# Choosing experts in single VectorE steps, and row numbers on GpSimd, in an audio tower with mixture-of-experts

## The chip, the cores and the metric

The kernel runs on one core of one Trainium2 chip. The metric is the device time of one execution in microseconds. TensorE is written PE here, VectorE DVE, ScalarE ACT, GpSimd POOL and the DMA-issuing engine SP, as in the profile.

## What is computed

Sixty-four sound samples of 20,000 values go through seven convolutions (128 channels each, strides 5, 2, 2, 2, 2, 2, 2), each followed by a normalisation over channels and a GELU. Each sample leaves 62 tokens. These get one more normalisation and a projection to 192 channels, an attention without softmax, and a feed-forward part in which every token goes to one of four "common" experts. Tokens beyond an expert's capacity go to one of four "unique" experts as well.

```python
for w, g, b, s in zip(conv_ws, ln_gs, ln_bs, strides):
    h = gelu(layernorm(conv1d(h, w, s), g, b))
h = layernorm(h, fln_g, fln_b) @ proj_w + proj_b
h = h + attention(layernorm(h))          # q k^T / 4, then times v; no softmax
pc = softmax(layernorm(h) @ Wsc + bsc)
route_c = argmax(pc)                     # pu, route_u likewise with Wsu
dropped = rank_within_expert(route_c, max(pc)) >= capacity
h = h + ffn(route_c) * scale_c + dropped * ffn(route_u) * scale_u
```

## The kernel before

**Stages.** The program sets up constants, then walks over 32 pairs of samples. Pair 0 and pair 31 are written out, and the 30 between them are turns of a hardware loop. After the loop comes a written-out end (`finish_order`, called the tail below), in which the last convolutions and the attention of five more passes run down. Last comes the feed-forward stage over the tiles of tokens that were sorted by expert.

**A turn.** `UNITS` lists eleven units of convolution work per turn. A unit of layers 1 to 3 makes two output tiles ("slots") with PE products that are called odd, mid, even and second. The even product and the last of the second ones read difference tiles that DVE makes (L1095, `differences`, at the word odd). ACT copies the mid product (L830), DVE adds it to each of the two results (L1103, `add_shared`, at the words even and second), ACT squares them (L845), PE sums the squares over channels (`colsum`, L1542), DVE works out reciprocal roots for six slots at a time (`statistics`, L1058 to L1076, in three pieces of four, four and five instructions), PE spreads them over the partitions into the one bank `ps_r` (`bcast`, L1553), DVE multiplies (L1116, `normalise`) and ACT applies the GELU (L855). A `bcast` may only start when DVE has normalised the slot before, since there is one bank, and when the statistics of its slot are complete.

**The table EXTRA.** `order()` writes the work of a turn as one list, which every engine walks through, each taking its own words. The table `EXTRA` says at which unit and at which of its places (first, early, half, even, mid, late, last) the small words stand: `c` colsums, `n` statistics pieces, `a` attention steps 0 to 9, `x` layer norm halves, `z`, `y`, `s`, `b`, `w` the preparation of the next pair's first layer, and, before the change, `r` (route) and `q` (place). All engines issue in order, so a word's place decides what queues behind it on each engine that takes part.

**Routing.** Attention step 7 transposes the normalised tokens (PE L1566) and copies them (ACT L816, DVE L1001). Step 8 gives the logits (PE L1594, L1595; DVE L1005 adds the bias). `route` makes `best`, `order_of`, `first` and `hot` in five DVE instructions (L1018 to L1023), each waiting for the one before through the helper `link`. Step 9 counts tokens per expert on PE (L1591, L1592) from `hot`, and DVE makes `spot` and `tally` (L1008, L1009). `place_rows` turns these into the row number `dest_c` of each token (L1030 to L1032). On POOL, `weights` (L727 to L739) works out the softmax weights from `lg` and `best` with powers, and then issues the indirect DMA that scatters the tokens to their rows (L748). POOL also makes the reciprocal root for the tokens' layer norms (`token_rstd`, L712). DVE applies it in `layernorm` (L968, L970). POOL's order is: `token_rstd` of step 6, `token_rstd` of step 0 of the next pair, then `weights` and the scatter; in the tail, `weights` and the scatter of one pass stand in front of `token_rstd` of the next pass.

## Time and profile before

| | us |
|---|---|
| median of 3 runs (2631.85 to 2639.3) | 2633.26 |
| the profiled execution | 2636.15 |
| its span, first to last instruction | 2634.3 |
| PE busy in the span | 2345.0 |
| DVE busy | 1740.9 |
| ACT busy | 1393.0 |
| POOL busy | 368.5 |

The span is 1.85 us shorter than the profiled execution itself, which lies outside all instructions. The loop with its written-out first and last turn covers the span from about 120 to 2127 us, the tail goes to about 2291 us, and the feed-forward stage to the end. A busy share of PE near 90% says that PE has the most work. What a moved step is worth is read from the short times in which PE stands and from what ended them.

### The profile page before, as it was taken

How to read it: one execution, taken by the hardware profiler on the slowest of the kernel's cores; microseconds unless marked ns; L12 is line 12 of the kernel's file. 1: busy time of each engine (PE TensorE's matmuls, PEld its weight loads, DVE VectorE, ACT ScalarE, POOL GpSimd, SP SyncE). 2: the span in 40 equal slices, each digit the busy share in tenths (PEclk: the TensorE clock that was granted, in tenths of full speed). 3: DMA queues.
4: the chain of work that ended last, by engine and by line, in shares of the span. 5: the costliest groups of instructions: out<-in, count | busy, mean ns of one | idle time of the engine just before them, and what ended most of it. 6: DMA issues, size and time to landing. Idle time of an engine off the chain costs nothing.

```text
span 2634.3 us, 56351 instructions
## 1 busy us (share of the span) xinstructions
PE 2345.0 (89%) x16084; PEld 1319.7 (50%) x16085; DVE 1740.9 (66%) x4511; ACT 1393.0 (53%) x2652; POOL 368.5 (14%) x592
## 2 busy tenths in 40 slices
PE   3999999999999999999999999999999966488998
PEld 1444444444444444444444444444444433378998
DVE  2677777777777777777777777777777765355222
ACT  1565566556566556566565566566556642022333
POOL 2000001000000001000000000000000112113544
PEclk8999999999999999999999999999999987589999
DMA  5000000000000000000000000000000011145764
GB/s 128 18 18 17 17 17 20 20 20 20 20 20 20 20 20 20 20 20 20 20 20 20 20 20 20 20 20 20 20 20 20 4 42 54 32 142 158 213 203 132
DMA packets 86637, 111.33 MB, mean 42 GB/s; under 512 B 32794, under 2 KB 75397, under 8 KB 86464
## 3 DMA queue, kind: packets, MB, share of 16 engines
q1 hardware_dynamic: 78688, 97.62, 12.6%
q0 software_dynamic: 7904, 13.17, 1.4%
q8 instruction: 21, 0.34, 0.1%
q14 instruction: 24, 0.20, 0.0%
HBM read 71.86 MB, written 44.07 MB: 44 GB/s over the span
## 4 chain that ended last, share of the span: by engine, by line
PE 54%; DVE 25%; issue 12%; ACT 6%; DVEq 2%; DMA 1%; SPq 1%; POOL 1%; ACTq 0%; POOLq 0%
PE ps_y L1476 17%; PE ps_c L1476 10%; PE ps_v L1542 3%; DVE pool L1116 3%; PE ps_r L1553 3%; DVE pool L1095 3%; PE ps_c L1465 3%; PE ps_r L1705 2%; PE ps_c L1705 2%; PE ps_w L1692 2%; ACT pool L845 2%; PE ps_y L1692 1%; DVE pool L1103 1%; DVE pool L1075 1%; PE ps_a L1573 1%
## 5 line engine op out<-in xcount | busy, mean ns | idle before, releaser
L1476 PE MATMUL ps_y<-pool 128*128 128x500 f32 x1816 | 904.9, 601 | 5.3 <-DVE pool L1095 3.7
L845 ACT ACTIVATE pool<-pool 128x500 f32<-128x500 f32 (+2 forms) x592 | 338.5, 572 | 446.5 <-DVE pool L1103 348.8
L855 ACT ACTIVATE pool<-pool,aff_sb 128x500 f32<-128x500 f32 (+2 forms) x557 | 429.0, 770 | 154.1 <-DVE pool L1116 154.0
L1116 DVE TENSOR_TENSOR pool<-pool,ps_r 128x500 f32<-128x500 f32 (+2 forms) x592 | 360.1, 608 | 176.5 <-PE ps_r L1553 168.7
L1103 DVE TENSOR_TENSOR pool<-ps_y,pool 128x500 f32<-128x500 f32 x454 | 307.4, 677 | 201.8 <-PE ps_y L1476 95.0
L1476 PE MATMUL ps_c<-pool 128*128 128x500 f32 (+2 forms) x1004 | 419.5, 523 | 10.3 <-ACT pool L839 4.1
L1476 PEld LDWEIGHTS ps_y<-pool 128*128 128x128 f32 x1816 | 302.2, 190 | 222.7 <-issue 184.4
L1553 PEld LDWEIGHTS ps_r<-parts,select_sb 128*128 128x128 bf16 x2368 | 150.4, 100 | 396.5 <-issue 285.8
L1553 PE MATMUL ps_r<-parts,select_sb 128*128 128x125 bf16 (+2 forms) x2368 | 219.5, 214 | 117.2 <-DVE pool L1116 79.6
L712 POOL TENSOR_TENSOR trs<-tv,mhalf 128x1 f32<-128x1 f32 x72 | 40.7, 566 | 1971.4 <-DVE tv L964 1971.3
L1095 DVE TENSOR_TENSOR pool<-pool 128x500 f32<-128x500 f32 x454 | 286.3, 672 | 12.8 <-ACT pool L823 12.8
L1476 PEld LDWEIGHTS ps_c<-pool 128*128 128x128 f32 x1004 | 169.6, 196 | 132.1 <-issue 61.9
L1542 PE MATMUL ps_v<-pool,mean_sb 128*32 128x125 f32 (+2 forms) x4736 | 195.0, 267 | 23.6 <-ACT pool L845 23.6
L1542 PEld LDWEIGHTS ps_v<-pool,mean_sb 128*32 128x32 f32 x4736 | 101.0, 109 | 186.4 <-issue 113.2
L823 ACT ACTIVATE pool<-ps_c,aff_sb 128x500 f32<-128x500 f32 x128 | 97.8, 764 | 179.3 <-PE ps_w L1465 179.3
L823 ACT ACTIVATE pool<-ps_w,aff_sb 128x500 f32<-128x500 f32 x256 | 182.3, 769 | 0.0
L830 ACT ACTIVATE pool<-ps_c 128x500 f32<-128x500 f32 x227 | 132.1, 582 | 92.6 <-PE ps_c L1476 92.6
L1465 PE MATMUL ps_c<-pool 32*128 32x500 f32 x256 | 144.4, 644 | 10.2 <-ACT pool L823 8.6
L1465 PE MATMUL ps_w<-pool 32*128 32x500 f32 x512 | 145.4, 645 | 0.0
L1465 PE MATMUL ps_a<-pool 32*128 32x500 f32 x256 | 144.6, 645 | 0.0
L895 ACT ACTIVATE pool<-ps_w,pool 128x128 f32<-128x128 f32 x186 | 51.3, 375 | 129.0 <-PE ps_w L1696 129.0
L895 ACT ACTIVATE pool<-ps_y,pool 128x128 f32<-128x128 f32 x186 | 51.3, 375 | 109.7 <-PE ps_y L1696 109.7
(246 smaller groups left out, 3080.2 us busy)
## 6 DMA issues: line engine op xcount, KB each, us to landing
pool<-in_w SPq DMA_DIRECT2D x62, 579.0 KB
xc_dram<-rows SPq DMA_DIRECT2D x128, 193.0 KB, 2.9
pool<-in_xt SPq DMA_DIRECT2D x480, 19.5 KB
pool<-xc_dram SPq DMA_DIRECT2D x34, 193.0 KB
pool<-in_w SPq DMA_DIRECT2D x8, 576.0 KB, 7.8
xu_dram<-rows SPq DMA_DIRECT2D x14, 194.0 KB, 5.0
pool<-xu_dram SPq DMA_DIRECT2D x28, 97.0 KB
pool<-xc_dram SPq DMA_DIRECT2D x34, 64.0 KB
```

The lines of the kernel that those rows point to most:

```text
L823: nc.scalar.activation(act0[:, r, :, 0:Q], act_in, ACT.Gelu, bias=aff_sb[:, 1, 0:1], scale=aff_sb[:, 0, 0:1]).then_inc(l0_gelu, 1)
L830: nc.scalar.activation(shared, ps_c[:, 0:N], ACT.Identity).then_inc(c_done, 1)
L845: nc.scalar.activation(sq[:, k % 2, 0:n], ycp[:, k % YCOPIES, 0:n], ACT.Square).then_inc(sq_done, 1)
L855: nc.scalar.activation(dst, src, ACT.Identity if layer == 7 else ACT.Gelu, bias=aff_sb[:, 1, layer:layer + 1], scale=aff_sb[:, 0, layer:la ...
L1095: nc.vector.tensor_tensor(wide(diff[:, at_d, a, :]), tile(layer, 2 * t + 4 * a), tile(layer, 2 * t + 2), ALU.subtract).then_inc(diff_ready, 1)
L1103: nc.vector.tensor_tensor(ycp[:, k % YCOPIES, :], ps_y[:, 0 if first else 1, 0:N], shared, ALU.add).then_inc(added, 1)
L1116: nc.vector.tensor_tensor(nrm[:, k % 2, 0:n], ycp[:, k % YCOPIES, 0:n], ps_r[:, 0:n], ALU.mult).then_inc(norm_done, 1)
L1465: last = mm(l0_banks[q][:, 0:N], w0r[rows, j % 2, :], xnorm[rows, h, :], start=True, stop=True)
L1476: return mm(wide(bank), w, rows, start=start, stop=stop)
L1542: last = mm(ps_v[QUAD * j:QUAD * (j + 1), cols], mean_sb[:, hot:hot + QUAD], sq[:, k % 2, j * w:(j + 1) * w], start=(place_in == 0 or at_o ...
L1553: last = mm(ps_r[:, j * w:(j + 1) * w], select_sb[:, j * BATCH + row, :], parts[:, batch % NB, cols], start=True, stop=True)
L1705: last = mm(out_banks[k][:, 0:C2], hid[k][:, f, :], w2_all[:, bass.ds(e * (FC * C2) + f * C2, C2)], start=(f == 0), stop=(f == FC - 1))
```

## The change

- `route` is cut into five steps, the words `r0` to `r4`, which stand at different places of units 5 and 6. Each waits at its start for the step before it, and not at its end. The logits' addition (step 8) no longer waits for itself.
- `place_rows` leaves DVE. POOL does it in five instructions, each waiting for the one before, and in front of `weights`. The reduction over four experts becomes two additions, and a copy turns the sum into an integer. `weights` has no waits of its own on `best` and `hot` any more: it comes behind `place_rows`, which waits for step 9's `spot` on DVE. The scatter no longer waits for DVE's `dest_ready`.
- The table EXTRA is laid out anew: `zmm`, two colsums, attention steps 5, 7, 8, 0 and 1, both `x` words and two statistics pieces stand elsewhere.
- In the tail the five steps of `route` follow each other as before, and `place_rows` on POOL comes in at step 9 there too.

```diff
+PICKS = 5
@@
-EXTRA = {0: {"early": "a4", "late": "c-2 c-1"},
-         1: {"mid": "n-0 n-1 c0 c1"},
-         2: {"early": "z n-2", "half": "y c2", "late": "a5", "last": "c3 c4 s a6"},
-         3: {"late": "c5"},
-         4: {"last": "x6"},
-         5: {"early": "c6 n00 c7 n01 a7", "even": "a8", "mid": "r", "last": "c8"},
-         6: {"early": "n02 a9 c9 q", "mid": "a0 b w c10"},
-         7: {"mid": "x0", "late": "c11"},
-         8: {"half": "a1", "mid": "n10 n11 c12 c13 a2", "late": "n12"},
-         9: {"late": "a3", "last": "c14"},
-         10: {"first": "c15"}}
+         1: {"mid": "c0 n-0 n-1 c1", "late": "z c2 n-2 a5"},
+         2: {"early": "y", "last": "c3 s c4"},
+         3: {"first": "a6"},
+         4: {"first": "x6 c5", "mid": "a7"},
+         5: {"early": "c6 c7", "half": "n00 n01 a8", "even": "r0 r1", "mid": "r2", "late": "r3"},
+         6: {"first": "r4", "early": "c8 n02 a9", "mid": "b w c9 c10 a0 x0"},
+         7: {"last": "c11"},
+         8: {"first": "c12", "early": "a1", "mid": "n10 n11 n12 c13 a2"},
+         9: {"mid": "a3", "last": "c14 c15"},
+         10: {}}
@@
+            def place_rows(n):
+
+                pool_e.wait_ge(dve_seq, n * ATT_LINKS + LINK0 + (LINKS_AT[9] + 1))
+                then(nc.gpsimd.tensor_tensor(spot[:], spot[:], hot[:, 0:NE], ALU.mult))
+                then(nc.gpsimd.tensor_tensor(spot[:, 0:2], spot[:, 0:2], spot[:, 2:4], ALU.add))
+                then(nc.gpsimd.tensor_tensor(spot_sum[:], spot[:, 0:1], spot[:, 1:2], ALU.add))
+                then(nc.gpsimd.tensor_tensor(spot_sum[:], spot_sum[:], padding, ALU.add))
+                then(nc.gpsimd.tensor_copy(dest_c[:, n:n + 1], spot_sum[:]))
@@ weights
-                pool_e.wait_ge(dve_seq, n * ATT_LINKS + LINK0 + (LINKS_AT[8] + 2))
-                pool_e.wait_ge(att_sb, n * ATT + 8 + 2)
-                    pool_e.wait_ge(dest_ready, n + 1)
@@ POOL, in the turns and in the tail
+                    place_rows(i - 1)
                     weights(i - 1)
@@ DVE, step 8
-                    link(nc.vector.tensor_tensor(lg[:], ps_a[:, 0:2 * NE], br_sb[:], ALU.add), base)
+                    nc.vector.tensor_tensor(lg[:], ps_a[:, 0:2 * NE], br_sb[:], ALU.add).then_inc(dve_seq, 1)
@@ DVE
-            def place_rows(i):
-
-                links[0] = LINK0 + LINKS_AT[9] + 1
-                base = i * ATT_LINKS
-                link(nc.vector.tensor_tensor(spot[:], spot[:], hot[:, 0:NE], ALU.mult), base)
-                link(nc.vector.tensor_reduce(spot_sum[:], spot[:], AX_X, ALU.add), base)
-                nc.vector.tensor_scalar(dest_c[:, bass.ds(i, 1)], spot_sum[:], padding, None, ALU.add).then_inc(dest_ready, 1)
```

**DVE in a turn, units 5 and 6.** The names: `lg` logits, `best` to `hot` the choice, L1103 or L1109 the additions for slots 8 and 9, L1116 or L1122 the normalisations of slots 0 and 1, `pool<-pool 128x500 x2` the differences for slot 10. Before:

```order
L1001 COPY rows<-pool 128x192
...
L1103 TENSOR_TENSOR pool<-ps_y,pool 128x500
...
L1005 TENSOR_TENSOR lg<-ps_a,br_sb 128x8
...
L1116 TENSOR_TENSOR pool<-pool,ps_r 128x500
L1018 TENSOR_REDUCE best<-lg 128x2
...
L1019 TENSOR_TENSOR order_of<-lg,best 128x8
...
L1021 TENSOR_TENSOR order_of<-order_of,basis_sb 128x8
...
L1022 TENSOR_REDUCE first<-order_of 128x2
...
L1023 TENSOR_TENSOR hot<-order_of,first 128x8
...
L1103 TENSOR_TENSOR pool<-ps_y,pool 128x500
```

After:

```order
L1012 TENSOR_TENSOR lg<-ps_a,br_sb 128x8
...
L1109 TENSOR_TENSOR pool<-ps_y,pool 128x500
...
L1027 TENSOR_REDUCE best<-lg 128x2
...
L1029 TENSOR_TENSOR order_of<-lg,best 128x8
...
L1122 TENSOR_TENSOR pool<-pool,ps_r 128x500
...
L1032 TENSOR_TENSOR order_of<-order_of,basis_sb 128x8
...
L1109 TENSOR_TENSOR pool<-ps_y,pool 128x500
...
L1034 TENSOR_REDUCE first<-order_of 128x2
...
L1122 TENSOR_TENSOR pool<-pool,ps_r 128x500
...
L1036 TENSOR_TENSOR hot<-order_of,first 128x8
...
L1101 TENSOR_TENSOR pool<-pool 128x500 x2
```

The block of five small instructions between the normalisation of slot 0 and the addition for slot 9 is spread over five places, the copy of step 7 has gone to a place further ahead, and the logits' addition stands in front of slot 8's.

**PE in a turn, units 5 and 6,** from slot 8's even product on. `ps_v` rows are colsums, `ps_r` rows bcasts (slots 1 and 2), `wr_sb` rows step 8, `hot` rows step 9, `nout` step 0. Before:

```order
L1594 MATMUL ps_a<-wr_sb,pool 128x8
...
L1553 MATMUL ps_r<-parts,select_sb 128x125 x4
L1542 MATMUL ps_v<-pool,mean_sb 32x125 x4
L1476 MATMUL ps_y<-pool 128x500
L1591 MATMUL ps_a<-hot,tri_h 128x4
L1592 MATMUL ps_a<-hot,ones_h 128x4
L1542 MATMUL ps_v<-pool,mean_sb 32x125 x4
L1476 MATMUL ps_c<-pool 128x500
L1476 MATMUL ps_y<-pool 128x500
L1553 MATMUL ps_r<-parts,select_sb 128x125 x4
L1563 MATMUL ps_a<-pool,nout 128x192
```

After:

```order
L1555 MATMUL ps_r<-parts,select_sb 128x125 x4
L1478 MATMUL ps_y<-pool 128x500
L1544 MATMUL ps_v<-pool,mean_sb 32x125 x4
L1593 MATMUL ps_a<-hot,tri_h 128x4
L1594 MATMUL ps_a<-hot,ones_h 128x4
L1478 MATMUL ps_c<-pool 128x500
L1478 MATMUL ps_y<-pool 128x500
L1555 MATMUL ps_r<-parts,select_sb 128x125 x4
L1544 MATMUL ps_v<-pool,mean_sb 32x125 x8
L1565 MATMUL ps_a<-pool,nout 128x192
```

The odd product of slot 10 now stands ahead of the first colsum, and the colsum of slot 9 has moved behind the bcast of slot 2, next to that of slot 10.

**DVE at the end of the change's reach, unit 8 (slots 14 and 15).** Before, the words `n12` stand behind slot 15's addition:

```order
L1066 TENSOR_TENSOR pool<-pool 128x125
...
L1103 TENSOR_TENSOR pool<-ps_y,pool 128x500
L1070 SCALAR_TENSOR_TENSOR high<-pool 128x125
L1071 SCALAR_TENSOR_TENSOR pool<-pool 128x125
```

After, in front of it:

```order
L1072 TENSOR_TENSOR pool<-pool 128x125
...
L1076 SCALAR_TENSOR_TENSOR high<-pool 128x125
L1077 SCALAR_TENSOR_TENSOR pool<-pool 128x125
...
L1082 SCALAR_TENSOR_TENSOR parts<-second,partm_sb,pool 128x125
L1106 REGISTER_ALU
L1109 TENSOR_TENSOR pool<-ps_y,pool 128x500
```

The statistics' last piece and the addition for slot 15 have changed places. The same was done in unit 1 with the piece `n-2`.

## Rows read from the trace of the kernel before

**Rows 1.** The waits in all turns, 120 to 2127 us: engine, line, releaser: total, times, longest.

```profile
PE ps_r L1553 <- DVE pool L1116: 69.2, 62, 2.5
PE ps_r L1553 <- DVE parts L1076: 33.0, 62, 0.9
PE ps_v L1542 <- ACT pool L845: 21.3, 62, 1.2
```

**Rows 2.** Timeline of one turn, PE: start, us, what, [idle before <- releaser].

```profile
1305.69 0.39 PE L1553 MATMUL ps_r<-parts,select_sb 128*128 128x125 bf16 x4 [0.58 <-DVE parts L1076]
...
1321.19 0.39 PE L1553 MATMUL ps_r<-parts,select_sb 128*128 128x125 bf16 x4 [0.57 <-DVE pool L1116]
...
1326.19 0.39 PE L1553 MATMUL ps_r<-parts,select_sb 128*128 128x125 bf16 x4 [0.48 <-DVE parts L1076]
...
1347.78 0.40 PE L1553 MATMUL ps_r<-parts,select_sb 128*128 128x125 bf16 x4 [1.64 <-DVE pool L1116]
...
1370.17 0.39 PE L1553 MATMUL ps_r<-parts,select_sb 128*128 128x125 bf16 x4 [0.58 <-DVE parts L1076]
```

**Rows 3.** Timeline of the same turn, DVE, units 5 and 6.

```profile
1319.32 0.26 DVE L1001 COPY rows<-pool 128x192 f32 x1 [0.23 <-DVE pool L1066]
...
1320.18 0.15 DVE L1005 TENSOR_TENSOR lg<-ps_a,br_sb 128x8 f32<-128x8 f32 x1
1320.46 0.67 DVE L1116 TENSOR_TENSOR pool<-pool,ps_r 128x500 f32<-128x500 f32 x1
1321.05 0.15 DVE L1018 TENSOR_REDUCE best<-lg 128x2 f32<-128x8 f32 x1
...
1322.03 0.68 DVE L1103 TENSOR_TENSOR pool<-ps_y,pool 128x500 f32<-128x500 f32 x1
...
1326.42 0.15 DVE L1030 TENSOR_TENSOR spot<-spot,hot 128x4 f32<-128x4 f32 x1
...
1327.17 0.68 DVE L1103 TENSOR_TENSOR pool<-ps_y,pool 128x500 f32<-128x500 f32 x1
```

**Rows 4.** The same, DVE, units 6 to 8.

```profile
1330.89 0.68 DVE L1103 TENSOR_TENSOR pool<-ps_y,pool 128x500 f32<-128x500 f32 x1 [0.28 <-PE ps_y L1476]
...
1336.34 0.54 DVE L968 TENSOR_SCALAR pool<-pool,mv,trs 128x192 f32<-128x192 f32 x1
...
1341.53 0.68 DVE L1103 TENSOR_TENSOR pool<-ps_y,pool 128x500 f32<-128x500 f32 x1 [1.01 <-ACT pool L830]
...
1347.44 0.28 DVE L1116 TENSOR_TENSOR pool<-pool,ps_r 128x124 f32<-128x124 f32 x1
```

**Rows 5.** Line 1095, all its instructions: count, ns min/median/max, first and last start.

```profile
L1095 DVE TENSOR_TENSOR pool<-pool x454: 664/672/680, 57.1 to 2179.8; 128x500 f32<-128x500 f32 x152
```

**Rows 6.** Timeline of the tail, POOL, fourth of five passes.

```profile
2256.27 0.20 POOL L727 TENSOR_TENSOR power<-lg,best 128x8 f32<-128x8 f32 x1 [3.13 <-DVE best L1018]
...
2258.27 0.20 POOL L730 TENSOR_TENSOR half_sum<-power 128x4 f32<-128x4 f32 x1
2258.55 0.19 POOL L731 TENSOR_TENSOR prob<-half_sum 128x2 f32<-128x2 f32 x1
...
2262.88 0.58 POOL L712 TENSOR_TENSOR trs<-tv,mhalf 128x1 f32<-128x1 f32 x1
```

**Rows 7.** Timeline of the tail, DVE: passes one, three and four.

```profile
2168.02 0.38 DVE L968 TENSOR_SCALAR pool<-pool,mv,trs 128x192 f32<-128x192 f32 x1 [3.52 <-POOL trs L712]
...
2235.28 0.38 DVE L968 TENSOR_SCALAR pool<-pool,mv,trs 128x192 f32<-128x192 f32 x1 [1.16 <-POOL trs L712]
...
2257.29 0.16 DVE L1008 TENSOR_TENSOR spot<-ps_a,tally 128x4 f32<-128x4 f32 x1 [0.30 <-PE ps_a L1592]
...
2263.50 0.38 DVE L968 TENSOR_SCALAR pool<-pool,mv,trs 128x192 f32<-128x192 f32 x1 [3.54 <-POOL trs L712]
```

**Rows 8.** Timeline at the tail's end: SP's first loads of token rows, PE's first transpose.

```profile
2293.99 0.33 SPq L661 DMA_DIRECT2D pool<-xc_dram  x1
...
2299.53 0.45 PE L1680 MATMUL ps_v<-id_sb,pool 128*128 128x128 f32 x1 [14.18 <-DMA pool<-xc_dram]
```

More of the change, by code:

```diff
@@ L151, in extra @@
             what, arg = KINDS[word[0]], word[1:]
-            before = what == "colsum" and arg[0:1] == "-" or what in ("att", "ln") and int(arg) >= LATE_ATT or what in ROUTING
+            before = what == "colsum" and arg[0:1] == "-" or what in ("att", "ln") and int(arg) >= LATE_ATT or what == "route"
             if before and first or what in PREP and not with_next:
@@ L214, in att @@
             out.append(("ln", (n, k)))
-        if k in (8, 9):
-            out.append((ROUTING[k - 8], (n, k)))
+        if k == 8:
+            out.extend(("route", (n, x)) for x in range(PICKS))
     def all_of(batch):
@@ L764, in _ @@
                 elif what == "att" and k[1] == 9:
+                    place_rows(PAIRS - 1 + k[0])
                     weights(PAIRS - 1 + k[0])
@@ L1011, in attention, with route @@
                 last.then_inc(att_sb, 1)
[L1013 to L1015 removed]
+            def route(i, piece):
+                links[0] = LINK0 + LINKS_AT[8] + 1 + piece
                 base = i * ATT_LINKS
                 lg_by, order_by, hot_by = [a[:].rearrange("p (u e) -> p u e", u=2) for a in (lg, order_of, hot)]
[L1018 to L1024 removed]
@@ L1034, in _ @@
+                last.then_inc(*((att_sb, 1) if piece == PICKS - 1 else (dve_seq, 1)))
             stt, ts, tt = nc.vector.scalar_tensor_tensor, nc.vector.tensor_scalar, nc.vector.tensor_tensor
@@ L1131, in body @@
                     elif what == "route":
-                        route(i - 1)
-                    elif what == "place":
-                        place_rows(i - 1)
+                        route(i - 1, k)
                     elif what == "ln":
@@ L1157, in _ @@
                 elif what == "route":
-                    route(PAIRS - 1 + k[0])
-                elif what == "place":
-                    place_rows(PAIRS - 1 + k[0])
+                    route(PAIRS - 1 + k[0], k[1])
                 elif what == "ln":
```

28 lines of the change are left out of this document (15 added, 13 removed).

## The prediction

> **What bounds the kernel now.** I read the waits over all turns first, then the timeline of one turn on PE, then on DVE, and last the tail on POOL. The reader should see three things. First, a turn lasts 64.48 us (1370.17 less 1305.69, the same instruction in two turns [rows 2]), and PE works in nearly all of it. What can be won is only what PE stands. Over the 31 turns PE stands 69.2 us because DVE has not yet normalised the slot before, 33.0 us because the statistics are not there, and 21.3 us for ACT's squares [rows 1]. That is 123.5 us, or 4.0 us a turn: the ceiling. Second, these waits stand at four bcasts and two colsums. In the turn shown the bcasts wait 0.58, 0.57, 0.48 and 1.64 us [rows 2]. Behind three of the four is a chain of DVE instructions, so that moving a wait on DVE only helps if the chain gets shorter or starts earlier. Third, in the tail there is little work left beside one attention pass, and POOL is on the path: DVE waits 3.52, 1.16 and 3.54 us for POOL's reciprocal root, which is queued behind `weights` and the scatter [rows 7].
>
> **The change, unit 1 and 2.** The piece n-2 moves in front of the differences for slot 4, so the statistics are ready more than 1 us before the bcast at 1305.69 asks, and its 0.58 us [rows 2] go. What is late next: the differences and the products now stand behind that piece on DVE, and PE reaches the even product of slot 4 and the bcast after next a little before DVE has finished for them. I estimate that 0.3 us come back there. Step 7 on PE now stands in front of the colsum that opens the next statistics and takes another 0.2. What reaches unit 5 is 0.1 us. Its bounds are 0 and 0.58.
>
> **Units 5 and 6.** Here DVE's chain runs from 1319.32 to the bcast at 1326.19, where PE waits for `parts` [rows 2, 3]. Taken out of the chain are the copy of step 7, 0.26 us, and the wait of the logits' addition for itself: this one took 0.28 us to the next start (1320.18 to 1320.46) where an instruction of 0.15 us with nobody waiting would take about 0.14 [rows 3]. Together 0.40 us. The five steps of route took 0.98 us as a block (1321.05 to 1322.03), 0.20 each [rows 3]. Alone between large instructions each still costs its 0.15 to 0.20, so spreading them costs or gives nothing in this chain. It brings the addition for slot 9 about 0.8 us ahead and `hot` about as much back; PE's step 9 is still reached at about the time that `hot` is there, with 0.1 us to wait. The wait of 0.57 at the bcast of slot 1 [rows 2] stays and even grows to some 0.9, since PE comes earlier there and the normalisation of slot 0 does not. So the bcast of slot 2 comes 0.1 + 0.4 = 0.5 us earlier.
>
> **place_rows** on DVE took 0.75 us (1326.42 to 1327.17) [rows 3]. It stands behind `parts`, so it is not in that chain. Without it slot 10 is added 1.25 us earlier, and of that only the square for slot 10 and its colsum profit: one of the two ACT waits a turn (21.3 us over 62 times, 0.34 each [rows 1]) goes. Against it, slot 9's colsum now stands behind the bcast instead of hiding in front of one that had to wait. Net 0.2 us. Sum at the first-layer group of unit 6: 0.7 us.
>
> **Units 7 and 8.** The largest wait, 1.64 us, is the bcast at 1347.78 for the normalisation at 1347.44 [rows 2, 4]. That chain starts with ACT's copy L830, for which the addition at 1341.53 waited 1.01 us [rows 4], and it goes over that addition, a normalisation, the statistics' three pieces and the addition for slot 15. Putting the third piece ahead of the addition changes the order of the same instructions, not their sum, and the wait's releaser remains. The chain starts 0.7 us earlier because PE does, and the moved colsum of slot 11 and ACT's copy of step 1, now ahead of L830, about cancel. So the whole turn becomes 0.7 us shorter, with some 3.3 us of PE's waits left. A bound on each side: 0.3 (only half of the chain's 0.40 and nothing of the rest) and 1.1 (all of the 0.58 survives too). Over 31 turns: 31 x 0.7 = **21.7 us won**, 9 to 34.
>
> **The tail.** Five passes run step 9, `weights` and the scatter. Before, `weights` started at `best`: 2256.27. Now POOL waits for `spot`, 2257.29 + 0.16, and about 0.08 more for the signal, 2257.53, and then does five instructions with a wait each. The nearest row is the pair at 2258.27 and 2258.55, 0.28 us from start to start [rows 6, 7]. Five make 1.40, so `weights` starts at 2258.93, 2.66 us later. The copy to an integer has no row on POOL; I price it like the others, and bound the five by 1.0 (0.20 each, without the waits) and 2.3 us (the copy like L712's 0.58 [rows 6] and half a microsecond of hold-ups more). The root at 2262.88 comes later by the same 2.66, since POOL has no gap between. In passes one, three and four DVE and with it PE wait for that root [rows 7], and all that follows is in order behind it: 3 x 2.66 = 8.0 us. In pass two, by the same timeline, POOL has over 1 us to spare after it. After pass five the scatter lands later by 2.66, and SP's load of token rows at 2293.99 with it, but PE's wait of 14.18 us until 2299.53 [rows 8] is largely for this load behind over 1 MB of expert weights, so I take 0.5 of 0 to 2.7. `place_rows` leaving DVE gives nothing in the tail, as PE already goes on at `tally`. **Lost: 8.5 us**, 7 to 14.
>
> **Sum.** 2636.15 - 21.7 + 8.5 = 2623.0 against the profiled execution, which lies 2.9 us above the median. Against the median: 2633.26 - 13.2 = **2620.1 us**, own range 2606 to 2636.
>
> **Rivals.**
>
> *The loop's gain is taken back (20%).* The wait at slot 1's bcast or the one at slot 8's takes all of it. For it: three of the four waits are chains through DVE, whose total hardly falls in the places that count. Against: 0.40 us really leave the chain in front of slot 2. Then 2633.26 + 8.5 = 2642.
>
> *More than one wait falls (10%).* If the 1.64 us at slot 8 halve as well, since the third statistics piece is done 0.6 us earlier, the turn gains 1.5: 46.5 - 8.5 = 38, 2595 us. Against: the bcast of slot 8 waits for slot 7's normalisation, which is as late as before in that chain.
>
> *Slower: DVE waits for POOL in unit 6 (9%).* The layer norm of step 0 now stands right behind the instruction whose root POOL has to make (0.58 [rows 6] and signals) and ahead of slot 11's addition, which before started at 1330.89 [rows 4]. This place costs DVE 0.7 of waiting and about 0.8 for the two instructions (L968 0.54 [rows 4] and its partner). The addition then comes no earlier than before, and the differences for slot 12 are ready about 0.1 us before PE asks. From the point at which this margin is gone, each 0.1 us more on DVE is 0.1 on PE. If the chain is 0.8 us longer than I make it, this costs 0.8 less the 0.1 and overtakes the gain: the turn ends 0.3 longer after what L1095, L830 and the first-layer group hand on, 9 us, with the tail 2651.
>
> *Slower: POOL holds DVE up (4%).* POOL has five more instructions of about 0.20 us a turn. If each held one of DVE's up for its whole length, DVE would lose 1.0 a turn, and with 0.7 won, 31 x 0.3 + 8.5 = 18: 2651 us. Against: L1095 reads two tiles in SBUF and runs beside POOL's powers in every turn, yet its 454 instructions all took 664 to 680 ns [rows 5]. Only L968 was 0.54 instead of 0.38 [rows 4, 7], once a turn.
> The Trainium skill, in "SBUF — State Buffer", section "SBUF: two separate sides", says that GpSimd and a VectorE instruction with two SBUF inputs hold a shared port exclusively, for the whole instruction. By that rule this rival could come true; the rows on L1095 do not show it on DVE's side.
>
> **Chances.** Forecast 57%, the rivals 20, 10, 9 and 4%. A measurement here can tell about 0.3%, 7.9 us, from no change: the borders are 2625.4 and 2641.2. The forecast lies below the lower one in three of four cases (0.43), with the second rival 0.53 faster. Half of the first rival and both slower ones make 0.22. The rest, 0.25, is no change. The range must reach the first rival, and leaves out most of the second and the slower two: 2602 to 2644.
>
> **What would show it.** In the new profile a turn should last 63.8 us. The bcast of slot -4 should wait no more, the one of slot 1 about 0.9, slot 2 about 0.5, slot 8 still about 1.5, and the colsum waits for ACT should nearly be gone. POOL should do the five new instructions in about 1.4 us, and in the tail DVE's waits for POOL's root should read about 6.2, 3.8 and 6.2 us. The prediction is wrong if the turn stays at 64.4, if the wait of slot 8 shrinks by over 0.5, or if DVE's additions behind step 0 start late enough for PE's even products to wait for L1095.

## The result and the profile after

The changed kernel takes 2604.67 us (median of 4 runs, 2602.08 to 2606.93), the kernel before, run beside it, 2632.56 us. The ratio is 0.989, 95% interval 0.9868 to 0.9913: 27.9 us faster, where 13.2 were forecast. The time lies 1.3 us below the forecast's own range (2606 to 2636) and inside the wider one that also holds the first rival (2602 to 2644). The sign was right; the size forecast was less than half of what came.

Two lengths carry this section. The **loop** is the time from the first to the last start of the products on DVE (L957 after, L950 before), 31 turns. The **rest** is the span less the loop: head, tail and feed-forward stage.

| | before | after |
|---|---|---|
| span of the profiled execution, us | 2634.3 | 2601.2 |
| loop, us | 1982.3 | 1942.0 |
| plain turns: mean, number | 64.46, 20 | 63.28, 24 |
| long turns: mean, number | 65.67, 9 | 64.41, 5 |
| rest, us | 652.0 | 659.2 |

(The first two turns are of other lengths and stand outside the two lines on turns.) The loop gave 40.3 us, not 21.7: 29 x 1.18 = 34.2 by the plain turn, and 9 x 1.21 - 5 x 1.13 = 5.2 because fewer turns are long. The rest lost 7.2 us, where 8.5 were forecast.

PE's waits in the turns, 120 to 2087 us, answer to [rows 1]: engine, line, releaser, total, times, longest.

```profile
PE ps_r L1555 <- DVE pool L1122: 70.3, 63, 2.8
PE ps_r L1555 <- DVE parts L1082: 19.7, 31, 0.7
PE ps_c L1478 <- ACT pool L846: 3.9, 25, 0.2
PE ps_y L1478 <- DVE pool L1101: 2.1, 2, 1.4
PE ps_v L1544 <- ACT pool L852: 0.8, 1, 0.8
```

The wait for the statistics stands once a turn now, not twice, and the colsum's wait for ACT's square (21.3 us in 62 waits before) is down to one of 0.8 us. The wait for the normalisation is what it was. PE's timeline of one turn answers to [rows 2], from the bcast of slot -4 to that of slot 8.

```profile
1276.30 0.38 PE L1555 MATMUL ps_r<-parts,select_sb 128*128 128x125 bf16 x4
...
1294.11 0.39 PE L1555 MATMUL ps_r<-parts,select_sb 128*128 128x125 bf16 x4 [0.54 <-DVE pool L1122]
...
1298.49 0.39 PE L1555 MATMUL ps_r<-parts,select_sb 128*128 128x125 bf16 x4 [0.64 <-DVE parts L1082]
...
1319.88 0.40 PE L1555 MATMUL ps_r<-parts,select_sb 128*128 128x125 bf16 x4 [1.67 <-DVE pool L1122]
```

Slot -4's bcast, the first row, waits no more. Slot 1 waits 0.54 (0.9 forecast), slot 2 waits 0.64 (0.5), slot 8 waits 1.67 (1.5). DVE's timeline in unit 5 answers to [rows 3]:

```profile
1292.16 0.17 DVE L1012 TENSOR_TENSOR lg<-ps_a,br_sb 128x8 f32<-128x8 f32 x1 [0.19 <-DVE pool L1072]
1292.43 0.68 DVE L1109 TENSOR_TENSOR pool<-ps_y,pool 128x500 f32<-128x500 f32 x1
1293.02 0.15 DVE L1027 TENSOR_REDUCE best<-lg 128x2 f32<-128x8 f32 x1
1293.21 0.17 DVE L1029 TENSOR_TENSOR order_of<-lg,best 128x8 f32<-128x8 f32 x1
1293.38 0.68 DVE L1122 TENSOR_TENSOR pool<-pool,ps_r 128x500 f32<-128x500 f32 x1
1293.97 0.16 DVE L1032 TENSOR_TENSOR order_of<-order_of,basis_sb 128x8 f32<-128x8 f32 x1
1294.19 0.68 DVE L1109 TENSOR_TENSOR pool<-ps_y,pool 128x500 f32<-128x500 f32 x1
1294.78 0.15 DVE L1034 TENSOR_REDUCE first<-order_of 128x2 f32<-128x8 f32 x1
1294.85 0.67 DVE L1122 TENSOR_TENSOR pool<-pool,ps_r 128x500 f32<-128x500 f32 x1
1295.43 0.16 DVE L1036 TENSOR_TENSOR hot<-order_of,first 128x8 bf16<-128x8 f32 x1
1295.51 1.26 DVE L1101 TENSOR_TENSOR pool<-pool 128x500 f32<-128x500 f32 x2
```

From the start of each step of `route` to the start of what follows are 0.19, 0.17, 0.22, 0.07 and 0.08 us, 0.73 in all; as a block they took 0.98 [rows 3]. The distance depends on what follows: 0.07 and 0.08 where L1122 comes behind L1034 and L1101 behind L1036, so that the large instruction starts before the small one has ended; but 0.17 where L1122 comes behind L1029, and 0.22 where L1109 comes behind L1032. The addition of the logits, with L1109 behind it, still holds 0.27 us (1292.16 to 1292.43).

The tail: POOL's timeline in the first pass answers to [rows 6], DVE's in the fourth to [rows 7], and PE's at its end to [rows 8].

```profile
2120.86 0.20 POOL L724 TENSOR_TENSOR spot<-spot,hot 128x4 f32<-128x4 f32 x1 [16.82 <-DVE spot L1015]
...
2121.93 0.18 POOL L728 CAST dest_c<-spot_sum 128x1 uint32<-128x1 f32 x1
2122.19 0.20 POOL L734 TENSOR_TENSOR power<-lg,best 128x8 f32<-128x8 f32 x1
```

```profile
2225.81 0.38 DVE L975 TENSOR_SCALAR pool<-pool,mv,trs 128x192 f32<-128x192 f32 x1 [6.15 <-POOL trs L711]
```

```profile
2263.81 0.45 PE L1682 MATMUL ps_v<-id_sb,pool 128*128 128x128 f32 x1 [16.17 <-DMA pool<-xc_dram]
```

The five instructions take 1.33 us (2120.86 to 2122.19). DVE's waits for the root are 6.14, 4.29 and 6.15 us in passes one, three and four (6.2, 3.8 and 6.2 forecast). The last transpose waits 2.0 us longer than before, not 0.5.

### The profile page after: what moved, and what is told of

Same layout as the page of the kernel before. It is cut to its first block and busy times, and to the rows that moved or that the text cites. A ratio compares the mean times of both kernels' runs of the same rounds, so it can differ in the third digit from the quotient of the medians.

```text
span 2601.2 us, 56325 instructions
## 1 busy us (share of the span) xinstructions
PE 2327.7 (89%) x16084; PEld 1303.8 (50%) x16085; DVE 1724.8 (66%) x4403; ACT 1397.4 (54%) x2652; POOL 399.5 (15%) x772
## 5 line engine op out<-in xcount | busy, mean ns | idle before, releaser
L1122 DVE TENSOR_TENSOR pool<-pool,ps_r 128x500 f32<-128x500 f32 (+2 forms) x592 | 359.8, 608 | 147.4 <-PE ps_r L1555 141.1
L1109 DVE TENSOR_TENSOR pool<-ps_y,pool 128x500 f32<-128x500 f32 x454 | 307.2, 677 | 222.9 <-PE ps_y L1478 154.1
L1478 PE MATMUL ps_c<-pool 128*128 128x500 f32 (+2 forms) x1004 | 411.9, 514 | 13.5 <-ACT pool L846 4.9
L1101 DVE TENSOR_TENSOR pool<-pool 128x500 f32<-128x500 f32 x454 | 286.5, 672 | 12.8 <-ACT pool L830 12.8
L1544 PE MATMUL ps_v<-pool,mean_sb 128*32 128x125 f32 (+2 forms) x4736 | 201.3, 267 | 3.4 <-ACT pool L852 3.4
```

Source lines behind the costliest of these rows:

```text
L1101: nc.vector.tensor_tensor(wide(diff[:, at_d, a, :]), tile(layer, 2 * t + 4 * a), tile(layer, 2 * t + 2), ALU.subtract).then_inc(diff_ready, 1)
L1109: nc.vector.tensor_tensor(ycp[:, k % YCOPIES, :], ps_y[:, 0 if first else 1, 0:N], shared, ALU.add).then_inc(added, 1)
L1122: nc.vector.tensor_tensor(nrm[:, k % 2, 0:n], ycp[:, k % YCOPIES, 0:n], ps_r[:, 0:n], ALU.mult).then_inc(norm_done, 1)
L1478: return mm(wide(bank), w, rows, start=start, stop=stop)
L1544: last = mm(ps_v[QUAD * j:QUAD * (j + 1), cols], mean_sb[:, hot:hot + QUAD], sq[:, k % 2, j * w:(j + 1) * w], start=(place_in == 0 or at_o ...
```

## The experiments

**Theory.** The parts are each worth more on PE's path than the forecast gave them: units 1 and 2 some 0.45 us a turn, the five single steps some 0.3, `place_rows` leaving DVE some 0.6, against some 12 us in the tail. **Rival,** the forecast's own reading: 0.1, nothing and 0.2 us, and the surplus comes from somewhere else, the long turns above all. Two runs serve each part, one that takes it out of the changed kernel and one that puts it alone into the kernel before. The readings are collected in a table behind them.

**e1_block:** the steps of `route` in one block.

```diff
-         5: {"early": "c6 c7", "half": "n00 n01 a8", "even": "r0 r1", "mid": "r2", "late": "r3"},
-         6: {"first": "r4", "early": "c8 n02 a9", "mid": "b w c9 c10 a0 x0"},
+         5: {"early": "c6 c7", "half": "n00 n01 a8", "mid": "r0 r1 r2 r3 r4"},
+         6: {"early": "c8 n02 a9", "mid": "b w c9 c10 a0 x0"},
```

> The changed kernel with the five steps of route in one block again, where they stood before (unit 5, mid). Theory A, the prediction's reading: a step costs 0.15 to 0.20 us wherever it stands, so the block changes nothing: a turn stays at 63.27 us, the time within 3 us of the changed kernel's 2604.7. Theory B: a step between large instructions is partly covered by its neighbours' ends and starts (in the trace of after, five steps take 0.72 us where the block took 0.98), and PE's wait for the statistics in front of slot 2's bcast grows from 0.64 by about 0.25: a turn of 63.5 us, the time 2612 to 2613, and more low-clock turns are possible on top.

Measured 2613.16 us, ratio to the kernel before 0.9927 (0.991 to 0.9943); the plain turn is 63.54. Theory B. PE's waits of this kernel, 120 to 2087 us:

```profile
PE ps_r L1555 <- DVE parts L1082: 35.4, 31, 1.1
```

It is the wait of slot 2's bcast: 1.14 us a turn in place of 0.64, twice the growth that theory B named. Slot 1's falls to about 0.2 us from 0.54, as `best` and `order_of` no longer stand in front of its normalisation. The turn is 0.26 us longer, and the block takes 0.98 us where the spread steps take 0.73.

**e6_before_split:** the counterpart, in the kernel before (its table, `place_rows` on DVE). The logits' addition has after's form here too and does not wait for itself.

```diff
-         5: {"early": "c6 n00 c7 n01 a7", "even": "a8", "mid": "r", "last": "c8"},
-         6: {"early": "n02 a9 c9 q", "mid": "a0 b w c10"},
+         5: {"early": "c6 n00 c7 n01 a7", "even": "a8 r0 r1", "mid": "r2", "late": "r3", "last": "c8"},
+         6: {"first": "r4", "early": "n02 a9 c9 q", "mid": "a0 b w c10"},
```

> The kernel before with one thing changed: the five steps of route stand singly at the five places that after has them, place_rows stays on DVE. Theory A, the prediction's reading (spreading is free): no change, a turn of 64.47 us, 2633. Theory B (the block's 0.98 us shrinks to 0.72 by overlap, seen as 0.27 us a turn in the changed kernel): a turn of 64.2 us, 8 us faster, 2625.

Measured 2621.58 us, ratio 0.9954 (0.9937 to 0.997); the plain turn is 64.12, 0.34 below before. Theory B, even a little more than it said.

**e4_old_units12:** the changed kernel with the old units 1 and 2.

```diff
-         1: {"mid": "c0 n-0 n-1 c1", "late": "z c2 n-2 a5"},
-         2: {"early": "y", "last": "c3 s c4"},
+         1: {"mid": "n-0 n-1 c0 c1"},
+         2: {"early": "z n-2", "half": "y c2", "late": "a5", "last": "c3 c4 s"},
```

> The changed kernel with units 1 and 2 of before's table (statistics of slot -4 behind the differences, step 7's and slot's 6 places as now). Theory A, the prediction's term: units 1 and 2 bring 0.1 us a turn: 3 us slower, 2608. Theory B: the whole 0.57 us of the wait at slot -4's bcast were saved and nearly nothing came back (the trace of after shows 0.4 to 0.6 us at this place and the next): a turn of 63.7 to 63.9 us, 13 to 18 us slower, 2618 to 2623.

Measured 2617.51 us, ratio 0.9942 (0.9923 to 0.9961); the plain turn is 63.74, 0.46 above after. Theory B by the turn, just under its range by the time. The 0.1 of theory A has 0.2 for the place of step 7 in it, which is no part of this edit: for what the edit does, the prediction's terms give 0.58 - 0.3 = 0.28.

**e5_new_units12:** the new units 1 and 2 in the kernel before.

```diff
-         1: {"mid": "n-0 n-1 c0 c1"},
-         2: {"early": "z n-2", "half": "y c2", "late": "a5", "last": "c3 c4 s a6"},
+         1: {"mid": "c0 n-0 n-1 c1", "late": "z c2 n-2 a5"},
+         2: {"early": "y", "last": "c3 s c4 a6"},
```

> The kernel before with units 1 and 2 of after's table, everything else as before. Theory A, the prediction's term (0.1 us a turn): a turn of 64.35 us, 3 us faster than before, 2630. Theory B, by the run with the old units 1 and 2 in the changed kernel (0.47 us a turn): a turn of 64.0 us and 14.5 us faster, 2619. If the saved time is swallowed by the next wait here (slot 1 and 2 bcasts, which in this kernel still have the long DVE chain behind them), it is A, and the 0.47 exists only together with the shorter chain.

Measured 2615.67 us, ratio 0.9927 (0.9899 to 0.9954); the plain turn is 64.03, 0.43 below before. Theory B: this edit of two lines of the table needs none of the others. Of the 17.6 us between the medians, the plain turns are 12.5 (29 x 0.43); the rest is three long turns fewer and a shorter rest in the profiled execution, which are not shown to be the edit's.

**e2_rows_on_dve:** `place_rows` back on DVE, in the loop and in the tail.

```diff
-         6: {"first": "r4", "early": "c8 n02 a9", "mid": "b w c9 c10 a0 x0"},
+         6: {"first": "r4", "early": "c8 n02 a9 q", "mid": "b w c9 c10 a0 x0"},
...
+            def place_rows(i):
+                dve.wait_ge(dve_seq, i * ATT_LINKS + LINK0 + LINKS_AT[9] + 1)
+                nc.vector.tensor_tensor(spot[:], spot[:], hot[:, 0:NE], ALU.mult).then_inc(place_seq, 1)
...
-                    place_rows(i - 1)
                     weights(i - 1)
```

> The changed kernel with place_rows back on DVE, in the loop (unit 6, after the addition for slot 10) and in the tail. Theory A (the prediction's terms): 0.2 us a turn are lost, 6 us, and the tail wins back what GpSimd's chain cost, 5.5 to 8.5 us: 2602 to 2605. Theory B: what made the two waits of colsums for ACT go (about 0.39 us a turn more than forecast) is that DVE is 0.75 us shorter in this place, so up to 0.5 us a turn is lost, the waits for ACT's squares come back, and the time is 2611 to 2616.

Measured 2615.48 us, ratio 0.9933 (0.9916 to 0.9949). The plain turn is 63.91, 0.63 above after, and ten turns are long; the rest is 12.2 us shorter. Theory B, in both of its halves. PE's waits of this kernel in the turns:

```profile
PE ps_r L1573 <- DVE parts L1096: 19.8, 31, 0.7
PE ps_v L1562 <- ACT pool L857: 17.3, 31, 1.3
```

The wait for the statistics is the same as in after; the one for ACT's square is back, once a turn and some 0.54 us each, most of the 0.63 us that the turn lost. One of them:

```profile
1314.96 0.42 PE L1562 MATMUL ps_v<-pool,mean_sb 128*32 128x125 f32 x8 [0.54 <-ACT pool L857]
```

**e10_before_pool:** `place_rows` on GpSimd in the kernel before, `route` a block, the rest of the table as before. The logits' addition has after's form here too.

```diff
-         6: {"early": "n02 a9 c9 q", "mid": "a0 b w c10"},
+         6: {"early": "n02 a9 c9", "mid": "a0 b w c10"},
...
                 if i:
+                    place_rows(i - 1)
                     weights(i - 1)
```

> The kernel before with one thing changed: place_rows stands on GpSimd, in the loop and in the tail; route stays a block, and the rest of the table is before's. Theory A, the prediction's terms: place_rows leaving DVE is worth 0.2 us a turn or less, 6 us, and the tail loses 8.5: 2636. Theory B (in the changed kernel its return to DVE cost 0.63 us a turn, and the tail's share was 12): 0.6 us a turn, 18 us, won, 10 lost: 2625, with PE's waits for ACT's squares nearly gone. Theory C: the 0.63 is worth so much only with the other steps laid out anew: a turn of 64.2 to 64.3, 2636 to 2639.

Measured 2631.14 us (ten runs, 2626.05 to 2638.41), ratio 0.9988 (0.9977 to 1.0). The plain turn is 63.87, 0.59 below before, as theory B says of the loop; but the time is not 2625. The profiled execution, 2637.9 us and one of the longest two of the ten, has 11 long turns and a rest of 668.2 us, 16.2 more than before. So this part alone brings 17 us in the plain turns (29 x 0.59) and gives nearly all of it back in the tail: neither of A and C, and B without its sum.

**e3_tail_on_dve:** `place_rows` on GpSimd in the loop only, on DVE in the tail.

```diff
-                    place_rows(PAIRS - 1 + k[0])
-                    weights(PAIRS - 1 + k[0])
+                    weights(PAIRS - 1 + k[0], alone=True)
...
+                elif what == "place":
+                    place_rows(PAIRS - 1 + k[0])
```

> The changed kernel, with place_rows on DVE in the tail alone; the loop stays as it is. Theory A: GpSimd's five instructions are on the path in three passes and behind the last scatter, and the tail becomes 5.5 to 8.5 us shorter: 2596 to 2599. Theory B: part of it comes back by the clock of TensorE in the passes, which was granted higher after the longer waits: 1 to 3 us, 2602 to 2604. The loop's turn must stay at 63.27 us by both.

Measured 2592.86 us, ratio 0.9847 (0.9831 to 0.9863): 11.8 us below after, with the loop as it was (63.28). More than theory A and against B. From one step 9 on PE (the count from `hot`) to the next, and from the last of them to the first transpose of the feed-forward stage, the passes take:

| us | pass 1 to 3 | 3 to 4 | 4 to 5 | 5 to the transpose | sum |
|---|---|---|---|---|---|
| before | 67.25 | 28.22 | 28.09 | 14.40 | 137.96 |
| after | 65.53 | 30.85 | 30.69 | 16.38 | 143.45 |
| e3 | 63.43 | 27.15 | 26.73 | 14.11 | 131.42 |

After and e3 differ only in where `place_rows` stands: 12.0 us. But before and e3 both have it on DVE, and e3 is 6.5 us shorter. So there is something else in this figure, and the windows show it: 10 us of the third pass, from its first transposes on, in before, in after and in e3 (columns: the stretch; its length; busy us and count of PE, PEld, DVE, ACT and POOL; granted clock; DMA).

```profile
2236.00:2246.00 10.00, 7.98 (x28) 5.79 (x28) 4.94 (x17) 2.07 (x6) 0.00 (x0) 0.50 0.00 1
```

```profile
2195.70:2205.70 10.00, 7.97 (x28) 5.78 (x28) 4.94 (x17) 2.07 (x6) 0.00 (x0) 0.50 0.01 2
```

```profile
2192.80:2202.80 10.00, 7.33 (x36) 5.07 (x36) 5.57 (x20) 2.07 (x6) 0.00 (x0) 0.65 0.01 2
```

Before and after run here at the level of 1.2 GHz; e3 has 2.4 GHz in about a third of the stretch and gets through 36 matmuls where they get through 28. At equal clock, before against after, the price of GpSimd's five instructions is 2.63 us from pass 3 to 4 and 2.60 from 4 to 5. From step 9 of pass one to the transpose behind it, also at 1.2 GHz in both, it is 2.62 (7.15 against 9.77), and at the end 1.98: 9.8 us in all. The 1.1 and 1.4 us more by which e3 is shorter there than before are the clock's. Theory B had the clock on the wrong side: e3 was granted more, not less. Why is open.

**e9_before_c14:** the rival on the long turns. The colsum of slot 14 is put in front of slot 8's bcast in the kernel before.

```diff
-         8: {"half": "a1", "mid": "n10 n11 c12 c13 a2", "late": "n12"},
-         9: {"late": "a3", "last": "c14"},
+         8: {"half": "a1", "mid": "n10 n11 c12 c13 a2", "late": "n12", "last": "c14"},
+         9: {"late": "a3"},
```

> The kernel before with one piece moved: the colsum of slot 14 from unit 9 in front of slot 8's bcast (unit 8, last), as in the run that did it in the changed kernel, where all turns of 64.4 us went and the plain turn stayed at 63.29. Theory A (the long turns come from this wait of PE of 1.64 us, after which the granted clock falls): the plain turn stays at 64.45, the ten turns of 65.67 go, 12 us: 2621. Theory B (the number of long turns changes from kernel to kernel for another reason): some of them stay, and the time is anywhere between 2621 and 2633.

Measured 2622.86 us, ratio 0.9952 (0.9936 to 0.9969); 29 of 29 turns are 64.51, none is long. Theory A. Of the 12.4 us between the medians, the profiled executions show 8.4 in the loop and 4.1 in the rest, which is not shown to be the edit's. What a long turn is, the windows of the kernel before show (same columns):

```profile
1280.00:1282.00 2.00, 0.46 (x8) 0.16 (x4) 1.93 (x7) 1.67 (x3) 0.00 (x0) 1.00 0.00 0
1282.00:1284.00 2.00, 1.90 (x8) 1.61 (x9) 0.71 (x2) 1.31 (x3) 0.00 (x0) 0.60 0.00 0
1284.00:1286.00 2.00, 2.00 (x5) 1.00 (x3) 0.00 (x0) 1.71 (x4) 0.00 (x0) 0.55 0.00 0
1286.00:1288.00 2.00, 2.00 (x26) 1.27 (x25) 1.56 (x4) 0.41 (x1) 0.00 (x0) 1.00 0.00 0
```

PE has stood 1.64 us for slot 8 until 1282.10; then the granted clock is near its lower level for some 4 us. In a plain turn (1345 to 1353) all such windows show 1.00 after the same wait. In e9 the wait is 1.29 to 1.30 us in every turn, and no turn is long.

**e7_c14_early:** the same in the changed kernel, on top of e3.

```diff
-         8: {"first": "c12", "early": "a1", "mid": "n10 n11 n12 c13 a2"},
-         9: {"mid": "a3", "last": "c14 c15"},
+         8: {"first": "c12", "early": "a1", "mid": "n10 n11 n12 c13 a2", "last": "c14"},
+         9: {"mid": "a3", "last": "c15"},
```

> The changed kernel with place_rows on DVE in the tail (2592.9), and the colsum of slot 14 moved from unit 9 in front of slot 8's bcast, where PE stands 1.67 us. Theory A (the wait at slot 8 has room, as its releaser is DVE's normalisation): the colsum of about 0.4 us is hidden in the wait, 0.2 to 0.4 us a turn, 6 to 12 us: 2581 to 2587. Theory B (the next waits, for the statistics that this colsum feeds and for slot 9's normalisation, take it back): no change, 2593. If the low-clock turns are tied to the length of this wait, their number falls as well; by the runs so far (2 to 12 of 31 turns with the same wait) I expect no clear change.

Measured 2584.75 us, ratio 0.9806 (0.9778 to 0.9834), 8.1 us below e3. Neither theory's mechanism: the plain turn is 63.29, so the hidden colsum won nothing there, as B says; the six long turns are gone (6 x 1.14 = 6.8 us), which I had not expected. That the time falls within theory A's 2581 to 2587 is luck.

**e8_a3_early:** attention step 3 in the same place instead of the colsum, on top of e3.

```diff
-         8: {"first": "c12", "early": "a1", "mid": "n10 n11 n12 c13 a2"},
-         9: {"mid": "a3", "last": "c14 c15"},
+         8: {"first": "c12", "early": "a1", "mid": "n10 n11 n12 c13 a2", "last": "a3"},
+         9: {"last": "c14 c15"},
```

> The changed kernel with place_rows on DVE in the tail, and attention step 3 moved from unit 9 in front of slot 8's bcast, into PE's wait of 1.67 us. Theory A: PE's part of the step, about 0.5 us, is hidden in the wait: 0.3 to 0.5 us a turn, 9 to 15 us: 2578 to 2584. Theory B: DVE's softmax step follows it between slot 8's and slot 9's instructions and makes the next normalisation late by what it takes, so 0 to +10 us: 2593 to 2603.

Measured 2679.15 us, ratio 1.0164 (1.0132 to 1.0197), the worst of all: turns of 66.36 and 66.76 in turn. Far beyond theory B, and by another way. PE's timeline of this kernel:

```profile
1312.40 0.91 PE L1595 MATMUL ps_a<-pool 128*128 128x384 f32 x2 [1.35 <-ACT pool L839]
...
1318.19 0.79 PE L1498 MATMUL ps_c<-pool 128*128 128x124 f32 x2 [2.02 <-ACT pool L855]
```

The step writes `ps_a`, which the first-layer group has just filled and ACT has not yet emptied. PE waits for ACT ahead of the bcast, and the bcast, and with it ACT's own work behind it, is late: a wait exchanged for two.

**e11_norm_first:** on top of e7, slot 7's normalisation ahead of slot 15's square in unit 8.

```diff
-            out += evictions[:2] + [("square", k + 1)]
-            evictions = evictions[2:]
-            bcast(k + 1 - LAG)
+            out += evictions[:2]
+            evictions = evictions[2:]
+            if u == 8:
+                bcast(k + 1 - LAG)
+                out.append(("square", k + 1))
+            else:
+                out.append(("square", k + 1))
+                bcast(k + 1 - LAG)
```

> The fastest version so far (place_rows on DVE in the tail, slot 14's colsum early, 2584.8) with the normalisation of slot 7 placed ahead of the addition for slot 15 in unit 8. Theory A (the wait at slot 8's bcast, 1.32 us there, stands behind this 0.67 us addition on DVE): the wait falls to about 0.7 and the turn by 0.4 to 0.6 us: 2566 to 2573. Theory B (what follows, ACT's square for slot 15 and the statistics of slots 12 to 15, is late instead): the wait shrinks and another takes its place, 2580 to 2590.

Measured 2585.8 us, ratio 0.9809 (0.9787 to 0.983), turn 63.30: no change against e7. The edit did not reach DVE, whose addition hangs on "second" and not on "square"; its timeline in this kernel still has the addition first:

```profile
1318.49 0.67 DVE L1132 TENSOR_TENSOR pool<-ps_y,pool 128x500 f32<-128x500 f32 x1
1319.08 0.27 DVE L1145 TENSOR_TENSOR pool<-pool,ps_r 128x124 f32<-128x124 f32 x1
```

So it tells only that this order on ACT does not matter.

**e12_add_behind:** the same with the addition moved on DVE.

```diff
                     elif what in ("even", "second"):
-                        add_shared(i, k + (what == "second"), what == "even")
+                        if (what, k) != ("second", 14):
+                            add_shared(i, k + (what == "second"), what == "even")
                     elif what == "bcast":
                         normalise(i, k)
+                        if k == 7:
+                            add_shared(i, 15, False)
```

> The run before this one moved slot 7's normalisation ahead of slot 15's square on ACT alone; on DVE the addition for slot 15 hangs on another word of the order and stayed in front, and the wait at slot 8's bcast stayed at 1.32 us. Now the addition stands behind the normalisation on DVE too. Theory A: PE's wait for slot 8 shrinks from 1.32 by the 0.6 us of the addition and the turn by 0.4 to 0.6 us, 12 to 18 us: 2567 to 2573. Theory B (the wait is the visible end of work that ACT and DVE owe for slots 8 to 15; the square for slot 15 and its colsum come late by as much): the wait at slot 8 shrinks, others grow, the turn stays within 0.1 us of 63.29, 2582 to 2589.

Measured 2568.45 us (5 runs), ratio 0.9755 (0.9741 to 0.9769). Theory A: the plain turn is 62.70, 0.60 less than in e11, with no long ones. DVE's and PE's timeline in this kernel:

```profile
1304.92 0.28 DVE L1145 TENSOR_TENSOR pool<-pool,ps_r 128x124 f32<-128x124 f32 x1
1305.12 0.67 DVE L1132 TENSOR_TENSOR pool<-ps_y,pool 128x500 f32<-128x500 f32 x1
```

```profile
1305.26 0.39 PE L1583 MATMUL ps_r<-parts,select_sb 128*128 128x125 bf16 x4 [0.73 <-DVE pool L1145]
```

The wait at slot 8 falls from 1.32 to 0.73 us, and the whole of it arrives in the turn. This kernel, with `place_rows` on GpSimd in the loop and on DVE in the tail, beats both: 64 us below the kernel before.

The readings of each part together, in us:

| part | alone in before | taken out of after | forecast |
|---|---|---|---|
| units 1 and 2, a turn | 0.43 (e5) | 0.46 (e4) | 0.28 (0.58 - 0.3) |
| single steps, a turn | 0.34 (e6) | 0.26 (e1) | 0 |
| `place_rows` off DVE, a turn | 0.59 (e10) | 0.63 (e2) | 0.2, colsums in it |
| sum, a turn | 1.36 | 1.35 | |
| `place_rows` in the tail | 16.2 lost (e10) | 12.4 lost (e3) | 8.5 lost |

The plain turn fell by 1.18 us in all, so the rest of the new table (the copy of step 7, steps 6 and 0 with their normalisation, the colsums) together gave nothing and cost about 0.2, where the forecast had 0.26 + 0.14 - 0.2 = 0.2 to gain; it was not tried part by part. One more thing is in the column "alone": e6 and e10 have after's form of the logits' addition, which no longer waits for itself. In e10 the next instruction starts 0.07 us after it, not 0.28 as before [rows 3]:

```profile
1310.19 0.15 DVE L1012 TENSOR_TENSOR lg<-ps_a,br_sb 128x8 f32<-128x8 f32 x1
1310.26 0.67 DVE L1122 TENSOR_TENSOR pool<-pool,ps_r 128x500 f32<-128x500 f32 x1
```

Up to 0.21 of e10's 0.59 may be this. In e6 the next instruction is the first step of `route`, 0.19 us after it, so that 0.09 of e6's 0.34 may be this. The column "taken out" is free of it.

The tail's line has a second reading. The rest was 659.2, 659.3, 661.5 and 668.2 us in the four kernels with `place_rows` on GpSimd in the tail (after, e1, e4, e10), and 642.2 to 652.0 in the ten others, 647.5 in the mean: the groups do not meet, and their means are 14.6 us apart. The pair of before and after, 7.2, is the closest of all: before has the longest rest of its group, after the shortest of the other. At equal clock the five instructions cost 9.8 us (e3); what the groups differ by beyond that is open.

## Why the prediction was right in sign and half in size

The steps that failed are three sizes in the loop's sum: what comes back in units 1 and 2, the price of spreading `route`, and the worth of `place_rows` leaving DVE.

**Units 1 and 2** were mis-sized. The mechanism held (slot -4's wait went from 0.58 to nothing). The failing step is "I estimate that 0.3 us come back there", for which no row stood: it leaves 0.28, and e5 and e4 measured 0.43 and 0.46, so that 0.12 to 0.15 comes back. This is 0.15 to 0.18 us a turn, some 5 us in all. The further 0.2 us, for the colsum behind step 7, had no row either. Step 7's move is in neither run; it is in the remainder of the table, which cost about 0.2 in all, and the runs do not show its own share.

**"Spreading them costs or gives nothing"** was wrong: 0.26 and 0.34 measured. I had taken each step at its duration, 0.15 to 0.20. The rows show that what counts is the distance to the next start: 0.20 inside the chain of steps that wait for each other, and 0.07, 0.08, 0.17 and 0.22 in front of the four large instructions, which makes 0.73 in place of 0.98. That is no rule for large instructions: in front of L1109 it was never under 0.19 (e10's block), and why these four differ is open. The 0.40 us that the forecast did count here, 0.26 for the copy of step 7 and 0.14 for the logits' addition, is not seen: the addition still holds 0.27 us in after, although it can do with 0.07 in front of a normalisation (e10), and the remainder of the table, with the copy in it, gave nothing. So this place has two errors that in part cancel. Nor did slot 1's wait grow to 0.9: it is 0.54, although it does grow to 0.84 in e6.

**place_rows in the loop** was mis-sized, too, and is the largest single miss: 0.59 and 0.63 against a net of 0.2 with the colsums, some 12 us in all. The failing step is the price of one wait for ACT's square, 0.34 us: taken out of the changed kernel, `place_rows` is worth a wait of some 0.54 (e2). The prediction's sum said that one of the two waits a turn for ACT's square would go, though its signs said that nearly all would. In the full change both went. Alone, each of two parts halves their number: e10 leaves 31 waits of 62 (12.7 us), e6 leaves 30 (7.3 us). That slot 9's colsum "stands behind the bcast instead of hiding" was to cost something, which would show not as a wait of its own but as time no longer hidden in slot 2's. That wait is 0.64 us, where 0.48 stood before; no run moved the colsum alone. Turn by turn, the three misses are about 0.18, 0.26 and 0.43 us, and the remainder of the table came out about 0.37 below its forecast: together the 0.5 us by which the plain turn beat the forecast's 0.7.

**Units 7 and 8** were right: the wait of slot 8 stayed (1.64 to 1.67). What was missed there is that this wait has a second price, the long turns. The fewer long turns gave 5.2 us of the surplus. Their number was 2 to 11 of 29 in the kernels with this wait at 1.64 to 1.67, so these 5.2 are no merit of the change that the runs could show.

**The tail:** the sizes of the waits were right (1.33 us for the five instructions against 1.40; 6.14, 4.29 and 6.15 against 6.2, 3.8 and 6.2). So was their price in the passes: 2.62, 2.63 and 2.60 us at equal clock, 2.66 forecast. Mis-sized is the end: "so I take 0.5 of 0 to 2.7", where the last transpose waits 2.0 us longer (16.17 against 14.18). PE's wait there follows the scatter for three quarters of its delay. With 2.0 the forecast's own sum would be 10.0. That only 7.2 were lost between before and after is the clock again: up to the third pass after is 1.7 us shorter than before (65.53 against 67.25), although the five instructions stand there too. The windows from the transpose of pass one to step 9 of pass two, before and then after (columns as in e3), show it:

```profile
2168.72:2192.38 23.66, 19.63 (x105) 11.91 (x105) 9.89 (x29) 8.53 (x18) 1.26 (x3) 0.76 0.01 1
```

```profile
2130.13:2151.43 21.30, 17.08 (x104) 10.93 (x105) 9.87 (x29) 8.52 (x18) 0.56 (x1) 0.86 0.01 1
```

The same work takes 2.36 us less at a granted clock of 0.86 than at 0.76, and 2.14 less (20.98 to 18.84) in the like stretch up to pass three, at 0.86 against 0.73. That the forecast's 8.5 us lost lies near the 7.2 that came is in part luck. By the prediction's own bounds, 9 us won and 14 lost, the range should also have reached 2638, not 2636.

**The rivals.** The loop's gain was not taken back. Slot 8's wait did not halve; more than one wait did fall, though, namely slot -4's and both of the colsums, which puts the result between the forecast and that rival. DVE waits for POOL's root in the loop 62 times, 26.7 us, where it never waited for it in before. The sign named for this rival, PE's even products waiting for the differences, stands in after's list twice, 2.1 us in all, so it did not come true. What the 26.7 us cost by another way was not tried. Nor is there a sign that POOL's instructions held DVE up. All of L1101's in after, as [rows 5] before:

```profile
L1101 DVE TENSOR_TENSOR pool<-pool x454: 660/672/681, 57.9 to 2140.6; 128x500 f32<-128x500 f32 x152
```

Median 672 ns as before, the longest 681 against 680, and putting five of POOL's instructions back on DVE (e2) made the turn 0.63 us longer. These durations alone say little on the five new instructions: in the turn looked at they run from 1302.98 to 1304.25, and L1101 starts at 1304.95, beside the power as before. The Trainium skill, "SBUF — State Buffer", section "SBUF: two separate sides", has GpSimd and such an instruction of VectorE hold a shared port in turn. DVE's side does not show it: the power had started first (1304.61, 1.65 us), and L1101 was not held. POOL's side does, in e2, where POOL reaches L742 just as DVE is at its differences:

```profile
1319.68 1.26 DVE L1115 TENSOR_TENSOR pool<-pool 128x500 f32<-128x500 f32 x2
```

```profile
1319.74 0.67 POOL L742 TENSOR_TENSOR half_sum<-power 128x4 f32<-128x4 f32 x1
1320.48 0.51 POOL L743 TENSOR_TENSOR prob<-half_sum 128x2 f32<-128x2 f32 x1
```

The two take 0.20 and 0.19 us in after and end here just behind the first and the second difference. So what was held up in these traces is POOL.

The loop's sum as measured is 29 x 1.18 + 5.2 + 0.7 for the first two turns = 40.1, the rest 7.2 the other way: 33 us between the two profiled executions, 27.9 between the medians.

## What to carry to other kernels

Price a small instruction by the distance from its start to the next start, not by its duration: for 0.15 to 0.17 us of duration it was 0.07 to 0.27 us here, according to what came next, so read it from a row with the same two neighbours. A chain of five small dependent ones shrank from 0.98 to 0.73 us when large independent ones stood between them. When a wait in front of the bottleneck engine is removed, write off only as much of it as a named row can take back. And cost the tail by itself when a piece of work moves to another engine: what is off the path in the loop can be on it in the tail. Here one piece of code belonged on GpSimd in the loop and on DVE behind it.

## What the runs showed that was not expected

In this kernel a wait of PE of 1.64 to 1.67 us in front of slot 8's bcast was followed, in 2 to 11 of 29 turns, by some 4 us at a granted clock of 0.55 to 0.60, that is mostly at 1.2 GHz of 2.4, which cost 1.1 to 1.2 us a turn. With the wait at 1.29 to 1.32 us (e9, e7, e11) or 0.73 (e12) it happened in none of 116 turns. So moving 0.3 us of work into that wait, which hardly changed the plain turn (63.28 to 63.29, 64.46 to 64.51), still won 8 to 12 us between the medians; the long turns that went are 6.8 us (e7) and 10.9 us (e9) of the profiled executions. All four kernels without long turns have slot 14's colsum in front of slot 8's bcast, so the runs do not separate the shorter wait from the colsum's new place. What decides in which turn the clock falls after the same wait stays open.
